# A fused linear-attention and expert layer on one core: a new order of the matrix blocks inside an attention step

## The chip, the cores and the metric

One core of one Trainium2 chip. The metric is device time in microseconds (us) of one execution; less is better. The kernel before was run three times for the median given below.

## The reference, cut to what matters

The layer takes X of 8 sequences with 1,024 tokens of 128 features, normalises each token, and adds three things: the token itself, a causal linear attention with 16 heads of 64, and a top-2-of-8 expert network.

```python
qn = max(norm(q, axis=-1), axis=-1); kn = max(norm(k, axis=-1), axis=-1)   # per head, over the sequence
q, k = q / qn, k / kn
kv  = cumsum(k[..., :, None] * v[..., None, :], axis=2)
num = cumsum(v, axis=2) + einsum('bhnd,bhnde->bhne', q, kv)
den = arange(1, n + 1) + einsum('bhnd,bhnd->bhn', q, cumsum(k, axis=2))
attention = (num / den[..., None]) @ Wo.T + bo
x = x + attention(layernorm(x)) + experts(layernorm(x))    # two best of eight experts per token
```

The change touches the attention part alone.

## The kernel before, in words

The 8,192 tokens are C = 64 chunks of 128 tokens (index g), CB = 8 chunks to a sequence (batch b, position c = g % 8). After a start-up stage, the main loop takes one chunk per step. Each engine has its own instruction stream, written out by hand without loops over addresses, and they meet through semaphores. A last stage runs the expert tiles in a hardware loop; the change leaves it alone.

In a step TensorE works through blocks, each a Python function that issues its matrix products in a row:

- `heads_from(g)` (lines 1388 to 1421): 8 products that bring in the sums of values (line 1401), 64 products of queries with the past state (line 1409), 64 products of scores with values (line 1420). All are 64 rows by 64 columns of the array.
- `outer(g+1)` (line 1435): 64 products of keys with values, the state's increment; 64 by 64.
- `scores` (line 1383): 64 products of keys with queries; 64 by 64.
- `keys(g+2)` (line 1369) and `turn(g)` (line 1446): 16 transposes each, on 64 rows and 128 columns; the first turns keys, the second the finished heads.
- `values(g+2)` (6 products of 512 columns), `project(g-1)` (line 1457, 16 products), `fill` (queries and keys of the next sequence, 24 products of 256 columns), `logits`, `transpose_x`: all on the whole 128 by 128 array. `norms` (line 1322): 8 products on 32 columns of the array.
- Once per sequence: `sums`, `rank`, and at the border (c = 7) `spread(b+1)` (line 1350), which brings the scale of the next sequence's queries and keys.

The order in TensorE's stream, for c from 1 to 6 with a next sequence to prepare, is: heads_from, values, transpose_x, project, outer, keys, scores, norms, fill, logits, turn. In the last sequence fill, norms and logits fall away, so that outer, keys, scores, turn and the next step's heads_from stand behind each other.

Results leave TensorE through eight PSUM banks. `psum_order()` (line 274 on) writes out the order in which the blocks use them; block number n uses bank n % 8, and waits (`wait_bank`) until the block eight places earlier has been read. VectorE (DVE) masks the scores (`mask`, line 928), divides the heads (`heads`, lines 936 to 945), adds the state (`state`, lines 959 and 963), copies fills (line 871), adds the projected chunk (`attended`, line 967), and chooses experts in small linked operations (`choose_first`, `choose_second`, `place_rows`, `place_rest`). ScalarE (ACT) copies keys, values and turned heads (lines 659, 664, 670), scales queries (`scale_q`, line 677), squares and normalises. GpSimd (POOL) scatters tokens to the experts; its waits in `within` pace those transfers by the blocks of TensorE.

At a border the scale goes: `norms`, DVE's `norm_max` and `scale_of` (its last operation writes R, line 913), `spread` on TensorE, `scale_out` on DVE (line 920) with the first half of the queries, `scale_q` on ACT with the other half, then `scores`.

Of the kernel before, what the change touches and what calls it, by code (L numbers as in the profile page):

```python
# [36 lines left out]
def build(nc, x, wkq, wv, wo, bo, rw, gate_up_w, down_head, down_tail, out):  # L37
# [9 lines left out]
    with ctx:  # L47
# [224 lines left out]
        def psum_order():  # L272

            for j in range(2):
                yield from uses_x(j)
            for j in range(NCP):
                yield from uses_fills(j, 0)
                yield from uses_logits(j)
                if j < 2:
                    yield from uses_x(j + 2)  # L280
                if j == 3:
                    yield ("VC", 0)
                if j > 0:
                    yield from uses_norm(j - 1, 1)
                yield from uses_fills(j, 1)
                yield from uses_norm(j, 0)
            yield from uses_V(0)
            yield from uses_norm(3, 1)
            yield from uses_V(1)
            yield from uses_KT(0)  # L290
            yield ("C", 0)
            yield from uses_S(0)
            yield from uses_D(0)
            yield from uses_KT(1)
            for g in range(C):
                b, c = g // CB, g % CB
                G, more = NCP * (b + 1) + c // 2, b < B - 1
                if c == 0 and g > 0:
                    yield ("O", g - 1)
                yield from uses_N(g)  # L300
                if c == CB - 1 and more:
                    yield from uses_norm(G, 0)
                    yield from uses_fills(G, 1)
                    yield from uses_V(g + 2)
                    yield from uses_norm(G, 1)
                    yield ("O", g - 1)
                    yield from uses_T(g)
                    yield ("C", b + 1)
                    yield from uses_D(g + 1)
                    yield from uses_KT(g + 2)  # L310
                    yield from uses_S(g + 1)
                    continue
                if g + 2 < C:
                    yield from uses_V(g + 2)
                if c in (0, 2, 4, 5) and more:
                    yield from uses_x(G + (c == 5))
                if c == 6 and more:
                    yield ("VC", b + 1)
                if c > 0:
                    yield ("O", g - 1)  # L320
                if g + 1 < C:
                    yield from uses_D(g + 1)
                if g + 2 < C:
                    yield from uses_KT(g + 2)
                if c == 0:
                    yield from uses_S(g + 1)
                if c < CB - 2:
                    yield from uses_S(g + 2)
                if c == rank_at(b):
                    yield ("R", b)  # L330
                if more:
                    if c > 0:
                        yield from uses_norm(G - 1 + c % 2, 1 - c % 2)
                    yield from uses_fills(G, c % 2)
                    if c % 2 == 0:
                        yield from uses_logits(G)
                yield from uses_T(g)
            yield ("tile",)
            yield ("O", C - 1)
# [132 lines left out]
        def _(pool):  # L472
# [56 lines left out]
            def within(step, n):  # L529
                if n == 0:  # L530
                    pool.wait_ge(a_N, 2 * step + 1)
                if n == 1:
                    pool.wait_ge(a_V, min(2 * (step + 2) + 2, 2 * C))
                if n == 2:
                    pool.wait_ge(a_O, step)
                if n == 3:
                    pool.wait_ge(a_D, 2 * (step + 1) + 2)
                if n == 4:
                    pool.wait_ge(a_T, step + 1)

            for b in range(B):
# [3 lines left out]
                if b == B - 1:  # L545
# [11 lines left out]
                    pool.wait_ge(s_blank, 7)  # L557
                    step = C - CB + 2
                    for c in range(3):
                        within(step, (0, 1, 3)[c])  # L560
# [20 lines left out]
                for c in range(CB):  # L581
# [11 lines left out]
                    scatter(g, 0)  # L593
                    if c > 0:
                        if b < B - 2 or c % 2 == 0:
                            pool.wait_ge(a_D, 2 * (step + 1) + 2)
# [30 lines left out]
        def _(act):  # L627
# [91 lines left out]
            keys_out(1)  # L719
            normalise(CB)  # L720
            normalise(CB + 1)
            scale_q(0, 2)

            for g in range(C):
                b, c = g // CB, g % CB
                G, more = NCP * (b + 1) + c // 2, b < B - 1
                if c > 0:
                    heads_out(g - 1)
                if c == CB - 1 and more:
                    if b < B - 2:  # L730
# [2 lines left out]
                    for f in range(4, 8):  # L733
                        square(G, f)
                    values_out(g + 2)
                    scale_root(b + 1)
# [4 lines left out]
                    scale_q(b + 1, 2)  # L741
                    continue
                if g + 2 < C:
                    values_out(g + 2)
                if c in (0, 2, 4, 5) and more:
                    x_hi(G + (c == 5))
                if c == rank_at(b):
                    act.wait_ge(s_mm, b + 1)
                    act.activation(mm[:], mm[:], ACT.Exp).then_inc(s_exp, 1)
                if g + 2 < C:  # L750
                    keys_out(g + 2)
                if c + 3 < CB:
                    scale_q(b, c + 3)
# [4 lines left out]
                if c in (1, 3, 4) and more:  # L758
                    n = c + 1 if c < 4 else c + 2
                    normalise(CB * (b + 1) + n)  # L760
                    normalise(CB * (b + 1) + n + 1)
# [55 lines left out]
        def _(dve):  # L817
# [336 lines left out]
            for g in range(C):  # L1154
                b, c = g // CB, g % CB
                G, more = NCP * (b + 1) + c // 2, b < B - 1
                if c == 0 and g > 0:
                    attended(g - 1)
                heads(g)
                if c == CB - 1 and more:  # L1160
                    for f in range(4, 8):
# [1 line left out]
                    norm_max(G, 0)  # L1163
                    norm_max(G, 1)
                    scale_of(b + 1)
                    attended(g - 1)
# [4 lines left out]
                if c in (0, 2, 4) and more:  # L1171
                    x_lo(G)
                if c == 5 and more:
                    x_lo(G + 1)
# [4 lines left out]
                if c == 6 and more:  # L1179
                    values_parts(b + 1)  # L1180
                if c == 0:
                    mask(g + 1)
                if c < CB - 2:
                    mask(g + 2)
                if c == 0 and not more:
                    choose_first(b)
                    choose_second()
                if c == rank_at(b):
                    place_rows(b)
                if more:  # L1190
                    if c > 0:
                        norm_max(G - 1 + c % 2, 1 - c % 2)
# [1 line left out]
                        copy_fill(G, 4 * (c % 2) + f)  # L1194
                    if c % 2 == 0:
                        logits_out(G)
                if c == 5 and more:
                    values_before(b + 1)
                if b < B - 2 and c == 6:
# [77 lines left out]
        def _(pe):  # L1277
# [207 lines left out]
            for g in range(C):  # L1485
                b, c = g // CB, g % CB
                G, more = NCP * (b + 1) + c // 2, b < B - 1
                if c == 0 and g > 0:
                    project(g - 1)
                heads_from(g)  # L1490
                if c == CB - 1 and more:
                    norms(G, 0)
# [1 line left out]
                        fill(G, f)  # L1494
                    values(g + 2)
                    norms(G, 1)
                    project(g - 1)
# [6 lines left out]
                if g + 2 < C:  # L1504
                    values(g + 2)
                if c in (0, 2, 4, 5) and more:
                    transpose_x(G + (c == 5))
                if c == 6 and more:
                    sums(b + 1)
                if c > 0:  # L1510
                    project(g - 1)
                if g + 1 < C:
                    outer(g + 1)
                if g + 2 < C:
                    keys(g + 2)
                if c == 0:
                    scores(g + 1)
                if c < CB - 2:
                    scores(g + 2)
                if c == rank_at(b):  # L1520
                    rank(b)
                if more:
                    if c > 0:
                        norms(G - 1 + c % 2, 1 - c % 2)
# [1 line left out]
                        fill(G, 4 * (c % 2) + f)  # L1526
                    if c % 2 == 0:
                        logits(G)
                turn(g)
            wait_bank(pe, "tile")  # L1530
            pe.wait_ge(f_xt[0], 16)
# [107 lines left out]
```

## Time and profile before

| | |
|---|---|
| median of three runs | 1244.84 us (1240.76 to 1248.43) |
| span of the profiled execution | 1242.8 us |
| TensorE busy | 1160.1 us, 93% of the span |
| TensorE weight loads | 1034.6 us, 83% |
| VectorE busy | 898.1 us, 72% |
| ScalarE busy | 716.8 us, 58% |
| GpSimd busy | 322.8 us, 26% |

The page gives no other time for the profiled execution than its span, which lies within the three runs and 2.0 us under their median. A matrix product appears as two records, its weight load (PEld) and its matmul (PE). Matmuls overlap, and their ends are modelled: the time that a block takes is read from its start to the start of the next block, not from its own length. "issue" as a releaser means that the engine waited for nothing that the profile shows.

### The profile page before, as it was taken

What the parts mean: (1) busy time and instruction counts of PE and PEld (TensorE: products, weight loads), DVE (VectorE), ACT (ScalarE), POOL (GpSimd) and SP (SyncE); (2) the same over time, 40 slices, a digit from 0 to 9 for tenths busy, and PEclk for the clock granted to TensorE, in tenths of its full rate; (3) what the DMA queues carried; (4) which work ended last, traced back from release to release, by engine and by line L of the source; (5) the groups of instructions that cost most, each with busy time, mean ns of one, the idle gap of its engine ahead of it and who ended that gap; (6) DMA issues with size and microseconds to landing.
All of it is one profiled execution on the core that took longest, in us unless ns stands there. A gap on an engine that the chain in (4) does not pass through costs nothing.

```text
span 1242.8 us, 58424 instructions
## 1 busy us (share of the span) xinstructions
PE 1160.1 (93%) x24428; PEld 1034.6 (83%) x24429; DVE 898.1 (72%) x2511; ACT 716.8 (58%) x1700; POOL 322.8 (26%) x459
## 2 busy tenths in 40 slices
PE   6899999999999999999999999999997999999990
PEld 5688888878887888788888878887887999999990
DVE  6888778877887787788878878877883444444445
ACT  5576566646765665656466656656553555555550
POOL 4000111111111111111111111132472555545551
PEclk9999999999999999999999999999997999999995
DMA  7000000000000000000000000001235777777788
GB/s 245 1 4 6 12 12 12 14 12 12 15 12 12 12 17 12 12 12 13 14 12 15 12 12 15 14 21 54 61 105 184 263 266 272 261 270 265 261 299 338
DMA packets 58759, 107.56 MB, mean 87 GB/s; under 512 B 8944, under 2 KB 29552, under 8 KB 58544
## 3 DMA queue, kind: packets, MB, share of 16 engines
q1 hardware_dynamic: 48096, 81.09, 18.9%
q0 software_dynamic: 9152, 19.06, 4.7%
q8 instruction: 178, 2.92, 1.0%
q10 hardware_dynamic: 1296, 4.19, 0.8%
q14 instruction: 37, 0.30, 0.1%
HBM read 28.67 MB, written 24.45 MB: 43 GB/s over the span
## 4 chain that ended last, share of the span: by engine, by line
PE 81%; DVE 10%; issue 3%; POOL 2%; DMA 2%; ACT 1%; SPq 0%; DVEq 0%; POOLq 0%; ACTq 0%
PE bank L1283 12%; PE bank L1285 10%; PE bank L1284 10%; PE bank L1457 8%; PE bank L1569 7%; PE bank L1383 6%; PE bank L1435 5%; PE bank L1322 4%; PE bank L1420 4%; PE bank L1409 4%; PE bank L1369 3%; PE bank L1446 2%; DVE qs L871 2%; PE bank L1401 2%; POOL sorted_tokens L570 1%
## 5 line engine op out<-in xcount | busy, mean ns | idle before, releaser
L515 POOL COPY xn<-meta 128x2 f32<-128x2 f32 x128 | 26.7, 209 | 657.5 <-PE bank L1420 292.8
L1240 DVE TENSOR_TENSOR aT<-bank,aT 128x256 f32<-128x256 f32 (+1 forms) x213 | 90.2, 423 | 146.0 <-ACT aT L786 140.9
L615 POOL DMA_INDIRECT expert_rows<-yt,wdi x142 | 137.3, 967 | 142.5 <-ACT yt L792 120.3
L659 ACT ACTIVATE kn<-bank 128x512 f32<-128x512 f32 x128 | 69.5, 595 | 145.5 <-PE bank L1369 145.5
L1283 PE MATMUL bank<-xTh,Wh 128*128 128x256 f32 x512 | 152.5, 298 | 0.6 <-DVE xs L865 0.6
L677 ACT ACTIVATE qs<-qs,cvec 128x128 f32<-128x128 f32 x480 | 146.1, 394 | 0.2 <-DVE cvec L920 0.2
L1284 PE MATMUL bank<-xTh,Wl 128*128 128x256 f32 x512 | 145.7, 285 | 0.0
L1285 PE MATMUL bank<-xTl,Wh 128*128 128x256 f32 x512 | 145.6, 284 | 0.0
L1283 PEld LDWEIGHTS bank<-xTh,Wh 128*128 128x128 f32 x512 | 98.6, 193 | 47.8 <-issue 44.7
L519 POOL DMA_INDIRECT sorted_tokens<-xn,slot x128 | 124.8, 975 | 52.1 <-POOL xn L515 49.8
L1283 PE MATMUL bank<-xtTh,cw 128*128 128x256 f32 (+1 forms) x426 | 132.3, 311 | 2.1 <-issue 1.8
L1457 PEld LDWEIGHTS bank<-WoT,numT 128*128 128x128 f32 x1024 | 122.4, 194 | 14.1 <-issue 11.9
L664 ACT ACTIVATE vaug<-bank 128x512 f32<-128x512 f32 x128 | 75.3, 596 | 99.2 <-PE bank L1285 94.1
L1457 PE MATMUL bank<-WoT,numT 128*128 128x128 f32 x1024 | 128.8, 279 | 0.2 <-ACT numT L670 0.2
L1285 PE MATMUL bank<-xtTl,cw 128*128 128x256 f32 (+1 forms) x426 | 121.0, 284 | 0.0
L1284 PE MATMUL bank<-xtTh,cw 128*128 128x256 f32 (+1 forms) x426 | 120.7, 283 | 0.0
L945 DVE TENSOR_TENSOR num<-bank,rden 64x256 f32<-64x256 f32 x256 | 108.0, 422 | 8.0
L786 ACT ACTIVATE aT<-bank 128x256 f32<-128x256 f32 (+1 forms) x213 | 81.6, 383 | 52.8 <-PE bank L1285 50.8
L1569 PE MATMUL bank<-dn,aT 128*128 (+1 forms) x864 | 108.9, 276 | 0.9 <-ACT yt L792 0.9
L653 ACT ACTIVATE sq<-qs 128x512 f32<-128x512 f32 x128 | 77.5, 629 | 52.6 <-DVE qs L871 43.7
L928 DVE SCALAR_TENSOR_TENSOR A<-bank,causal 128x512 f32<-128x512 f32 x128 | 81.8, 686 | 35.1 <-PE bank L1383 35.1
L1569 PEld LDWEIGHTS bank<-dn,aT 128*128 128x128 f32 (+1 forms) x864 | 103.3, 192 | 1.2 <-issue 1.1
(216 smaller groups left out, 2683.7 us busy)
## 6 DMA issues: line engine op xcount, KB each, us to landing
cw<-guh SPq DMA_DIRECT2D x71, 352.0 KB
cw<-gul SPq DMA_DIRECT2D x71, 352.0 KB
xt<-sorted_tokens SPq DMA_DIRECT2D x71, 132.0 KB, 2.2
er<-expert_rows SPq DMA_DIRECT2D x15, 512.0 KB, 7.0
xa<-in_x SPq DMA_DIRECT2D x8, 512.0 KB, 10.4
out<-xa ACTq DMA_DIRECT2D x7, 512.0 KB, 5.8
gu<-in_gate_up_w SPq DMA_DIRECT2D x8, 352.0 KB, 3.4
expert_rows<-yt,wdi POOLq DMA_INDIRECT x142, 2.3
```

The source lines that it names most:

```text
L519: pool.indirect_dma_start(xs_d, bass.IndirectOffsetOnAxis(ap=slot[:, g % XR, k:k + 1], axis=0), xn[:, g % XR, :], None).then_inc(c_out[k][ ...
L615: pool.indirect_dma_start(ys_d, bass.IndirectOffsetOnAxis(ap=wdi[:, q:q + 1], axis=0), yt[:, q, :], None).then_inc(f_sc[q], 16)
L677: last = act.activation(q_, q_, ACT.Copy, scale=cvec[:, p:p + 1])
L786: act.activation(aT[0:k, s, t, :], bank[1 + FT * s + t][0:k, 0:W], ACT.Silu).then_inc(f_sl, 1)
L928: dve.scalar_tensor_tensor(A[:, g % 2, par], pbank("S", g, par)[:].rearrange("p (h i) -> p h i", i=DH), 1.0, causal[:].unsqueeze(1).broadc ...
L945: last = dve.tensor_tensor(num[halves(t), 4 * hg:4 * hg + 4, 1, :], v[halves(1 - t), :, 0:DH], rden[halves(1 - t), hg, 1].unsqueeze(2).bro ...
L1240: last = dve.tensor_tensor(a_, bank[1 + FT * s + t][0:k, W:2 * W], a_, ALU.mult)
L1283: pe.matmul(dst, ah, bh, start=start, stop=False)
L1284: pe.matmul(dst, al, bh, start=False, stop=False)
L1285: return pe.matmul(dst, ah, bl, start=False, stop=stop)
L1457: last = pe.matmul(pbank("O", g)[:, 0:D], numT[:, p, :], WoT[:, p, :], start=(p == 0), stop=(p == HP - 1))
L1569: last = pe.matmul(bank[7][:, P * h:P * h + P], aT[0:k, s, t, P * h:P * h + P], dn[0:k, t, bass.ds(ex, 1), :].rearrange("p a f -> p (a f)" ...
```

## The change

For c from 1 to 6 the order of TensorE's blocks becomes: scores(g+1), heads_from(g), outer(g+1), norms, fill, logits, rank, values, transpose_x, sums, project, keys(g+2), turn(g). Scores are made one chunk ahead instead of two. At c = 0 it is: project, heads_from, outer, scores, values, fill, logits, keys, turn. At c = 7 transpose_x is new, and outer stands ahead of spread instead of behind it. The streams of DVE, ACT and the PSUM order follow, POOL's paces are re-tied. The number of products is the same.

```diff
@@ TensorE
                 if c == 0 and g > 0:
                     project(g - 1)
+                if 0 < c < CB - 1:
+                    scores(g + 1)
                 heads_from(g)
                 if c == CB - 1 and more:
...
                     norms(G, 1)
+                    if b < B - 2:
+                        transpose_x(G + 1)
                     project(g - 1)
                     turn(g)
+                    outer(g + 1)
                     spread(b + 1)
-                    outer(g + 1)
                     keys(g + 2)
                     scores(g + 1)
                     continue
-                if g + 2 < C:
-                    values(g + 2)
-                if c in (0, 2, 4, 5) and more:
-                    transpose_x(G + (c == 5))
-                if c == 6 and more:
-                    sums(b + 1)
-                if c > 0:
-                    project(g - 1)
                 if g + 1 < C:
                     outer(g + 1)
-                if g + 2 < C:
-                    keys(g + 2)
                 if c == 0:
                     scores(g + 1)
-                if c < CB - 2:
-                    scores(g + 2)
-                if c == rank_at(b):
-                    rank(b)
+                    if g == 0:
+                        transpose_x(G)
+                    values(g + 2)
                 if more:
...
+                if c == rank_at(b):
+                    rank(b)
+                if c > 0 and g + 2 < C:
+                    values(g + 2)
+                if c in (1, 3, 5) and more:
+                    transpose_x(G + 1)
+                if c == 6 and more:
+                    sums(b + 1)
+                if c > 0:
+                    project(g - 1)
+                if g + 2 < C:
+                    keys(g + 2)
                 turn(g)
@@ ScalarE
                 if c > 0:
+                    if g + 1 < C:
+                        keys_out(g + 1)
                     heads_out(g - 1)
...
+                if c + 2 < CB:
+                    scale_q(b, c + 2)
...
                 if more:
-                    for f in range(4):
+                    for f in range(2):
+                        square(G, 4 * (c % 2) + f)
+                if c > 0 and g + 2 < C:
+                    values_out(g + 2)
+                if c in (1, 3, 5) and more:
+                    x_hi(G + 1)
+                if more:
+                    for f in range(2, 4):
                         square(G, 4 * (c % 2) + f)
@@ VectorE
+                if 0 < c < CB - 1:
+                    mask(g + 1)
                 heads(g)
...
-                if c > 0:
-                    attended(g - 1)
                 if g + 1 < C:
                     state(g + 1)
...
+                if c == rank_at(b):
+                    place_rows(b)
+                if c in (1, 3, 5) and more:
+                    x_lo(G + 1)
+                if c == 6 and more:
+                    values_parts(b + 1)
+                if c > 0:
+                    attended(g - 1)
@@ GpSimd
                         if b < B - 2 or c % 2 == 0:
-                            pool.wait_ge(a_D, 2 * (step + 1) + 2)
+                            pool.wait_ge(a_V, 2 * (step + 2) + 2)
```

The PSUM order is changed in step with TensorE's.

## Rows read from the trace of the kernel before

**Rows 1.** Busy time by engine in the main stage: microseconds (instructions), clock, DMA share.

```profile
core 0: us, PE busy (x) PEld busy (x) DVE busy (x) ACT busy (x) POOL busy (x), PEclk, DMA share, GB/s
80.00:920.00 840.00, 812.34 (x20794) 700.70 (x20796) 681.89 (x1914) 512.97 (x1153) 157.75 (x263) 1.00 0.06 19
```

**Rows 2.** Waits of TensorE, 80 to 855 us: total, times, longest.

```profile
PE bank L1420 <- issue: 8.0, 8, 1.4
...
PE bank L1383 <- issue: 2.4, 4, 1.0
```

**Rows 3.** Timeline of TensorE over one step: start, length, line, count.

```profile
430.42 0.71 PE L1446 MATMUL bank<-ident,num 64*128 64x64 f32 x16
431.06 0.30 PE L1401 MATMUL bank<-VC,sel 64*64 64x260 bf16 x4
...
433.27 0.50 PE L1283 MATMUL bank<-Wvh,xTh 128*128 128x512 f32 x1
433.61 0.39 PE L1284 MATMUL bank<-Wvh,xTl 128*128 128x512 f32 x1
433.84 0.39 PE L1285 MATMUL bank<-Wvl,xTh 128*128 128x512 f32 x1
...
436.86 1.17 PE L1435 MATMUL bank<-vaug,kn 64*64 64x65 f32 x64
437.96 0.71 PE L1369 MATMUL bank<-ident,ks 64*128 64x64 f32 x16
438.60 1.22 PE L1383 MATMUL bank<-qs,ks 64*64 64x64 f32 x64
439.75 1.07 PE L1322 MATMUL bank<-sq,nsel 128*32 128x512 f32 x8
```

**Rows 4.** Timeline of TensorE where two chunks' scores stand together, c = 0.

```profile
410.06 2.17 PE L1383 MATMUL bank<-qs,ks 64*64 64x64 f32 x128
412.16 0.39 PE L1283 MATMUL bank<-xTh,Wh 128*128 128x256 f32 x1
```

**Rows 5.** Busy time by engine over one sequence's eight steps.

```profile
402.18:516.22 114.04, 110.14 (x2773) 95.08 (x2768) 92.53 (x259) 69.87 (x157) 18.59 (x32) 1.00 0.04 13
```

**Rows 6.** DMA queues in those eight steps: packets, MB, share of 16 engines.

```profile
q8 instruction: 22, 0.36, 1.4%
```

**Rows 7.** DMA queues from 416.6 to 419.8 us, the only queue that moved anything.

```profile
q8 instruction: 1, 0.02, 2.5%
```

**Rows 8.** Timeline of TensorE in that stretch.

```profile
419.61 0.56 PE L1420 MATMUL bank<-vaug,A 64*64 64x65 f32 x19 [1.35 <-issue]
```

**Rows 9.** Timeline of TensorE in the last sequence, 874 to 924 us.

```profile
874.04 0.70 PE L1435 MATMUL bank<-vaug,kn 64*64 64x65 f32 x32
...
887.63 0.34 PE L1383 MATMUL bank<-qs,ks 64*64 64x64 f32 x8 [0.36 <-issue]
...
889.73 0.79 PE L1420 MATMUL bank<-vaug,A 64*64 64x65 f32 x29
891.89 0.80 PE L1420 MATMUL bank<-vaug,A 64*64 64x65 f32 x35 [1.37 <-issue]
892.62 0.50 PE L1283 MATMUL bank<-Wvh,xTh 128*128 128x512 f32 x1
...
896.00 1.21 PE L1435 MATMUL bank<-vaug,kn 64*64 64x65 f32 x64
...
923.12 2.02 PE L1457 MATMUL bank<-WoT,numT 128*128 128x128 f32 x16 [0.25 <-ACT numT L670]
```

**Rows 10.** Timeline of TensorE and ScalarE at a border, 510 to 515 us.

```profile
510.89 0.71 PE L1446 MATMUL bank<-ident,num 64*128 64x64 f32 x16
512.00 0.36 PE L1350 MATMUL bank<-R,psel 128*128 128x8 f32 x2 [0.39 <-DVE R L913]
512.62 1.27 ACT L677 ACTIVATE qs<-qs,cvec 128x128 f32<-128x128 f32 x4
514.03 0.96 PE L1383 MATMUL bank<-qs,ks 64*64 64x64 f32 x49
```

**Rows 11.** Busy time by engine in the step c = 4.

```profile
458.11:471.98 13.87, 13.87 (x360) 12.18 (x357) 12.85 (x43) 9.13 (x23) 2.31 (x4) 1.00 0.04 13
```

More of the change, by code:

```diff
@@ L299, in psum_order @@
                     yield ("O", g - 1)
+                if 0 < c < CB - 1:
+                    yield from uses_S(g + 1)
                 yield from uses_N(g)
@@ L305, in psum_order @@
                     yield from uses_norm(G, 1)
+                    if b < B - 2:
+                        yield from uses_x(G + 1)
                     yield ("O", g - 1)
                     yield from uses_T(g)
+                    yield from uses_D(g + 1)
                     yield ("C", b + 1)
-                    yield from uses_D(g + 1)
                     yield from uses_KT(g + 2)
@@ L312, in psum_order @@
                     continue
-                if g + 2 < C:
-                    yield from uses_V(g + 2)
-                if c in (0, 2, 4, 5) and more:
-                    yield from uses_x(G + (c == 5))
-                if c == 6 and more:
-                    yield ("VC", b + 1)
-                if c > 0:
-                    yield ("O", g - 1)
                 if g + 1 < C:
                     yield from uses_D(g + 1)
-                if g + 2 < C:
-                    yield from uses_KT(g + 2)
                 if c == 0:
                     yield from uses_S(g + 1)
-                if c < CB - 2:
-                    yield from uses_S(g + 2)
-                if c == rank_at(b):
-                    yield ("R", b)
+                    if g == 0:
+                        yield from uses_x(G)
+                    yield from uses_V(g + 2)
                 if more:
@@ L336, in psum_order @@
                         yield from uses_logits(G)
+                if c == rank_at(b):
+                    yield ("R", b)
+                if c > 0 and g + 2 < C:
+                    yield from uses_V(g + 2)
+                if c in (1, 3, 5) and more:
+                    yield from uses_x(G + 1)
+                if c == 6 and more:
+                    yield ("VC", b + 1)
+                if c > 0:
+                    yield ("O", g - 1)
+                if g + 2 < C:
+                    yield from uses_KT(g + 2)
                 yield from uses_T(g)
@@ L532, in within @@
                 if n == 1:
+                    pool.wait_ge(a_D, min(2 * (step + 1) + 2, 2 * C))
+                if n == 2:
                     pool.wait_ge(a_V, min(2 * (step + 2) + 2, 2 * C))
-                if n == 2:
+                if n == 3:
                     pool.wait_ge(a_O, step)
-                if n == 3:
-                    pool.wait_ge(a_D, 2 * (step + 1) + 2)
                 if n == 4:
@@ L559, in _ @@
                     for c in range(3):
-                        within(step, (0, 1, 3)[c])
+                        within(step, (0, 2, 3)[c])
                         put_meta(b * CB + c, 0)
@@ L721, in _ @@
             normalise(CB + 1)
-            scale_q(0, 2)
             for g in range(C):
@@ L740, in _ @@
                     scale_q(b + 1, 1)
-                    scale_q(b + 1, 2)
                     continue
-                if g + 2 < C:
-                    values_out(g + 2)
[L745 to L753, printed above, removed]
+                if c + 2 < CB:
+                    scale_q(b, c + 2)
+                if c == 0:
+                    if g == 0:
+                        x_hi(G)
+                    values_out(g + 2)
+                if c in (1, 3, 5) and more:
+                    normalise(CB * (b + 1) + c + 1)
+                    normalise(CB * (b + 1) + c + 2)
                 if c == 5 and b < B - 2:
@@ L757, in _ @@
                     act.preload_act_table(ACT.Sqrt)
[L758 to L761, printed above, removed]
+                if c == rank_at(b):
+                    act.wait_ge(s_mm, b + 1)
+                    act.activation(mm[:], mm[:], ACT.Exp).then_inc(s_exp, 1)
                 if more:
-                    for f in range(4):
+                    for f in range(2):
[3 more added lines that the diff above has]
+                if c in (1, 3, 5) and more:
+                    x_hi(G + 1)
+                if more:
+                    for f in range(2, 4):
                         square(G, 4 * (c % 2) + f)
@@ L1165, in _ @@
                     scale_of(b + 1)
+                    if b < B - 2:
+                        x_lo(G + 1)
                     attended(g - 1)
@@ L1170, in _ @@
                     continue
[L1171 to L1174, printed above, removed]
-                if c > 0:
-                    attended(g - 1)
                 if g + 1 < C:
                     state(g + 1)
-                if c == 6 and more:
-                    values_parts(b + 1)
                 if c == 0:
                     mask(g + 1)
-                if c < CB - 2:
-                    mask(g + 2)
+                    if g == 0:
+                        x_lo(G)
                 if c == 0 and not more:
@@ L1196, in _ @@
                         logits_out(G)
+                if c == rank_at(b):
+                    place_rows(b)
+                if c in (1, 3, 5) and more:
+                    x_lo(G + 1)
+                if c == 6 and more:
+                    values_parts(b + 1)
+                if c > 0:
+                    attended(g - 1)
                 if c == 5 and more:
@@ L1489, in _ @@
                     project(g - 1)
+                if 0 < c < CB - 1:
+                    scores(g + 1)
                 heads_from(g)
@@ L1503, in _ @@
                     continue
-                if g + 2 < C:
-                    values(g + 2)
-                if c in (0, 2, 4, 5) and more:
-                    transpose_x(G + (c == 5))
-                if c == 6 and more:
-                    sums(b + 1)
-                if c > 0:
-                    project(g - 1)
                 if g + 1 < C:
                     outer(g + 1)
-                if g + 2 < C:
-                    keys(g + 2)
                 if c == 0:
                     scores(g + 1)
-                if c < CB - 2:
-                    scores(g + 2)
-                if c == rank_at(b):
-                    rank(b)
+                    if g == 0:
+                        transpose_x(G)
+                    values(g + 2)
                 if more:
@@ L1528, in _ @@
                         logits(G)
+                if c == rank_at(b):
+                    rank(b)
+                if c > 0 and g + 2 < C:
+                    values(g + 2)
+                if c in (1, 3, 5) and more:
+                    transpose_x(G + 1)
+                if c == 6 and more:
+                    sums(b + 1)
+                if c > 0:
+                    project(g - 1)
+                if g + 2 < C:
+                    keys(g + 2)
                 turn(g)
```

5 lines of the change are left out of this document (2 added, 3 removed).

## The prediction

> **What bounds the kernel now.** I read the stages first. From 80 to 920 us, the main loop that the change reorders, TensorE is busy 812 of 840 us at a granted clock of 1.00 (2.4 GHz), VectorE 682, ScalarE 513 [rows 1]. So TensorE sets the pace, and VectorE, at 81%, is close behind it. Next I read what TensorE waits for between 80 and 855 us. No engine and no bank stands high in the list. The waits that matter are in mid-block, in L1420 (8 times, 8.0 us) and L1383 (4 times, 2.4 us), and their releaser is "issue" [rows 2]: the engine waited for nothing that the profile ties to data. Third, the timeline gives the price of each block of a clean step, from start to start: turn 0.64 us, heads_from 2.21, outer 1.10, keys 0.64, scores 1.15 [rows 3]. What the change can alter on TensorE is then only two things: what it costs to go from one kind of block to another, and the waits named "issue".
>
> What is "issue" here? Over one sequence TensorE has 2,773 matmuls and 2,768 weight loads on record, 5,541 instructions [rows 5], and the queue that carries instructions brought 22 packets, 0.36 MB [rows 6]: 16 KB each, one packet for 252 recorded instructions, 256 with the semaphore waits that a busy row leaves out. In the stretch around the gap of 1.35 us at 419.61 that packet is all that any queue moved [rows 7, 8]. The gaps also keep that distance. In the last sequence one gap ends at 887.63; then come 8 scores, the 16 of turn, the first 72 of heads_from and 29 of L1420, 125 products or 250 instructions, and the next gap ends at 891.89 [rows 9]. I read this as a stream that arrives in blocks of 256: TensorE starves when it eats a block faster than the next one comes. Where blocks are large (fill, values, project) 256 instructions last many microseconds. In the 64 by 64 blocks a product takes some 16 ns, and 128 products last about 2.1 us.
>
> The Trainium skill has this mechanism, in "Runtime: NRT & Kernel Launch", section "Instruction fetch mechanics": the stream is refilled in blocks of 256 instructions while the current one runs, and the page holds that the refill stays hidden, since dispatch is slower than the fill. The trace agrees on the block [rows 5, 6] and disagrees on the hiding, where small products run [rows 8, 9]. By the page's rule term 2 below would be nothing, which is the first rival.
>
> **Term 1: fewer switches on TensorE, a gain.** Before, a step with fills passes between kinds of block eight times: turn to heads, heads to values, project to outer, outer to keys, keys to scores, scores to norms, norms to fill, fill or logits to turn. After it is four: turn to scores, outer to norms, norms to fill, project to keys. The price: 128 scores in a row take 412.16 - 410.06 = 2.10 us [rows 4], 16.4 ns each, so 64 would take 1.05; standing alone they take 1.15 [rows 3]. One switch is 0.10 us. An upper bound is 2 x 1.15 - 2.10 = 0.20, a lower one half of my value. Entering values from a 64 by 64 block has another cost: its first product holds the engine 0.34 us, the next 0.23 [rows 3]; that 0.11 goes. A step saves 4 x 0.10 + 0.11 = 0.51 us; 42 steps (c = 1 to 6 of seven sequences) make 21 us. At c = 0 seven switches become three, 8 x 0.4 = 3; in six steps of the last sequence six become three and the 0.11 goes, 6 x 0.41 = 2.5. Sum: -27 us, between -11 and -48.
>
> **Term 2: the instruction stream, a loss.** After, keys, turn, scores, heads_from and outer stand behind each other: 16 + 16 + 64 + 136 + 64 = 296 products, over 592 instructions, more than two blocks of 256, in 5.7 us. Before, the two dense runs of a step are turn with heads_from (152 products) and outer with keys and scores (144), each little longer than one block, so that a block rarely lies wholly in one. The trace of before holds the new run already: in the last sequence, without fills, outer, keys, scores, turn and heads_from stand together, the same 296. From 874.04 to 923.12 us are five such runs and four pairs of values and project; a pair is 896.00 - 892.62 = 3.38 us [rows 9]. (49.08 - 4 x 3.38) / 5 = 7.11 us a run, against 1.10 + 0.64 + 1.15 + 0.64 + 2.21 = 5.74 clean [rows 3]: 1.37 us too long. One rank (0.13) and one late numT (0.25, [rows 9]) are in it once, some short wait for VectorE may be too; I take 1.2 for the stream. Before, the middle steps lose 8.0 + 2.4 = 10.4 us in 12 gaps [rows 2], over 775 / 114 x 8 = 54 steps: 0.19. The difference is 1.0 us, for 42 steps 42 us. At c = 0 heads_from, outer and scores make 264 products. A block starts inside a run in as many places as the run has instructions beyond 256: 272 there, 336 in the long run, so 1.2 x 272 / 336 = 0.97, less the 0.19; 8 x 0.78 = 6 us. The last sequence has the run before and after. Sum: +48 us. Bounds: nothing, if the stream keeps up in the new order; and, if every run starved twice at the longest gap of rows 9, 2 x 1.37 - 0.19 = 2.55 us a step, 107 + 6 = +113. I stay by the mean of the five runs, since they hold the same products.
>
> **Term 3: the border, a small loss.** Before, spread waits 0.39 us for R [rows 10], then outer and keys (1.10 + 0.64) lie between it and scores, which start 2.03 us after it. ScalarE's half of the scaled queries ends at 513.89, 1.89 us after spread began [rows 10]. So scores are almost released by keys and by the scale at once. After, outer (1.10) fills spread's wait: spread starts at turn's start + 0.64 + 1.10 = 1.74 instead of 512.00 - 510.89 = 1.11, 0.63 later, and only keys is left to cover 1.89 us. Scores start at 1.74 + 1.89 = 3.63 after turn instead of 3.14: +0.5 us, seven borders, +3.5 us. Bounds: -3 (the wait for R goes and nothing comes of it) and +7. The moved transpose_x is 2 products either way. x_lo now stands ahead of scale_out on VectorE, and fits in while spread waits for outer.
>
> **Term 4: VectorE and the others, nothing.** mask(g+1) now stands first and attended(g-1) behind the fills' copies, so VectorE waits for project near the step's end, and the small operations of expert choice come after that. The step c = 4 of before shows 12.85 of 13.87 us busy on VectorE [rows 11], and a clean step of after would be half a microsecond shorter. If VectorE is late by over a microsecond, outer's second half waits: its third and fourth bank were those of the scores eight places earlier, which mask must have read. I put this at 1 us (an estimate, twice what the step gets shorter) for the step after place_rest, six times, 6 us, if TensorE ran clean. Term 2 makes the steps longer than they were, so I cost it at nothing. ScalarE's squares, keys_out and scale_q have 39% of idle time [rows 1] and run a step ahead of their readers; POOL's scatters and the weight DMAs off SP are paced by the blocks and nobody in the loop waits for them.
>
> **The sum.** -27 + 48 + 3.5 = +24.5 on the profiled span of 1242.8 gives 1267.3. The runs' median is 2.0 us above that span: about 1269 us.
>
> **The rivals.** First, faster: the stream is refilled in time after all, by the rule of the page named above. What speaks for it: many blocks of before fall into dense runs without a gap, mostly where slow blocks came just ahead, and project now stands ahead of the run. Against it: the last sequence has project ahead of its run too, and loses 1.37 us each time [rows 3, 9]. Then term 1 stands alone with the border and VectorE's lateness: 1244.8 - 27 + 3.5 + 6 = 1227 us. It decides from a loss of under 0.2 us a run. Chance 0.14. Second, a draw: keys and turn, with 20 ns an instruction instead of 8, now stand at the head of the run, and where they delay the eating the loss is only 0.5 us a step more: 42 x 0.5 + 3 = 24, and 24 - 27 + 3.5 = 0.5, 1245 us. Chance 0.19. Third, worse: each run starves twice, as the one that ends at 892.62 did, with 0.36 and 1.37 [rows 9]: (1.73 - 0.19) x 42 + 6 = 71 us, and -27 + 71 + 3.5 = +47.5, 1292 us. Chance 0.11. That the blocks don't come together as written (a bank wait splitting scores, heads and outer) is the VectorE case of term 4: it would cost the gain of term 1 and bring no stream stalls, near 1250 us; it is in the draw.
>
> **The numbers.** My forecast has 0.56. The range is 1236 to 1295: down to most of the draw, up past the third rival, to term 2 at about 1.6 us a step. A difference of 1% (12 us) is about what a measurement of this kernel can tell. Slower by over 1%: 0.67 (the forecast above 1257, and the third rival); within 1%: 0.19 (the draw); faster by over 1%: 0.14 (the first rival).
>
> **What would show it.** Right: in the middle steps TensorE's waits by "issue" rise from some 10 us to 40 or more, sit within L1383, L1409, L1420 and L1435, one or two a step, 250 instructions apart; a clean run of scores, heads_from and outer is 0.3 us shorter than the blocks' sum before; values start without the 0.34; at the border scores wait for ScalarE by about a microsecond. Wrong: runs of 296 products without gaps, which would give the first rival; or waits for masks and states on VectorE at outer, which would make it the bound.

## The result, and the profile after

The changed kernel takes 1288.63 us (median of four runs, 1288.03 to 1296.05); the kernel before, run beside it, 1243.46. The ratio is 1.038 [1.0342, 1.0417]. The forecast was 1269 us in a range of 1236 to 1295: the direction and the mechanism came as forecast; two terms of the sum were mis-sized, term 2 above all.

The page of the changed kernel: span, busy time by engine, and the shares of the chain that ended last.

```profile
span 1287.0 us, 58424 instructions
...
PE 1149.7 (89%) x24428; PEld 1031.7 (80%) x24429; DVE 887.7 (69%) x2511; ACT 709.0 (55%) x1700; POOL 320.9 (25%) x459
...
PE 80%; DVE 8%; issue 7%; DMA 2%; POOL 1%; ACT 1%; SPq 0%; DVEq 0%; POOLq 0%; ACTq 0%
```

TensorE has the same number of products and is busy 10.4 us less than the 1160.1 of before, but idle 54.6 us more (1287.0 - 1149.7 = 137.3 against 1242.8 - 1160.1 = 82.7). The change took work off TensorE and gave it more waiting. One sequence of eight steps, from project to project, answers to [rows 5], with the instruction queue's row for the same stretch under it.

```profile
422.08:540.58 118.50, 108.33 (x2774) 94.51 (x2768) 91.28 (x259) 69.02 (x159) 18.41 (x32) 1.00 0.04 12
```

```profile
q8 instruction: 22, 0.36, 1.2%
```

The sequence is 4.46 us longer at the same clock, with TensorE busy 1.81 us less; 22 packets of instructions arrive, as before [rows 6]. VectorE and ScalarE are busy a little less in a longer time, so neither has become the bound. What TensorE waits for in the main stage, 80 to 890 us, answers to [rows 2] (L1396 is now the scores, L1422 and L1433 heads_from, L1448 outer):

```profile
PE bank L1433 <- issue: 26.1, 25, 1.7
PE bank L1448 <- issue: 25.3, 18, 1.9
PE bank L1396 <- DVE st L970: 6.1, 6, 1.0
...
PE bank L1422 <- issue: 5.0, 8, 1.2
...
PE bank L1396 <- issue: 2.2, 4, 0.8
```

Waits named "issue" inside the small products sum to 58.6 us in 55 gaps, against 10.4 in 12 [rows 2]. Over the whole span they are:

```profile
PE bank L1448 <- issue: 31.5, 23, 1.9
PE bank L1433 <- issue: 29.2, 28, 1.7
...
PE bank L1422 <- issue: 8.0, 10, 1.6
...
PE bank L1396 <- issue: 3.3, 5, 1.0
```

That is 72.0 us in 66 gaps: the 58.6, 2.3 in the first chunks ahead of 80 us, and the rest in the last sequence, past 890 us. In the kernel before the whole span has 16.8 us in 20:

```profile
PE bank L1420 <- issue: 11.9, 11, 1.4
...
PE bank L1383 <- issue: 3.4, 6, 1.0
...
PE bank L1409 <- issue: 0.8, 2, 0.5
PE bank L1446 <- issue: 0.7, 1, 0.7
```

The next view is one long run, TensorE's timeline at c = 1 of the fourth sequence, to be read beside [rows 3].

```profile
434.62 0.72 PE L1382 MATMUL bank<-ident,ks 64*128 64x64 f32 x16
435.17 0.66 PE L1459 MATMUL bank<-ident,num 64*128 64x64 f32 x16
435.76 1.16 PE L1396 MATMUL bank<-qs,ks 64*64 64x64 f32 x64
436.74 0.29 PE L1414 MATMUL bank<-VC,sel 64*64 64x260 bf16 x4
...
437.90 0.88 PE L1433 MATMUL bank<-vaug,A 64*64 64x65 f32 x45
440.44 0.51 PE L1433 MATMUL bank<-vaug,A 64*64 64x65 f32 x18 [1.66 <-issue]
...
441.86 0.64 PE L1335 MATMUL bank<-sq,nsel 128*32 128x512 f32 x4
```

From keys to norms it takes 7.24 us. In a stretch without a gap 63 products of L1433 take 0.93 us (346.48 to 347.41 in the step shown under term 2), 14.8 ns each, so 45 take 0.67 us. But the row before the gap lasts until 440.44, 2.54 us: 1.87 us are lost from start to start (the records show 1.66, since a matmul's end is modelled). Without the gap the five blocks take 5.37 us, against 5.74 in [rows 3]. The gap sits between two products of one block, with no bank and no operand between them.

### The profile page after: what moved, and what is told of

Same layout as the page of the kernel before. It is cut to its first block, busy times and chain, and to the rows that moved or that the text cites. A ratio compares the mean times of both kernels' runs of the same rounds, so it can differ in the third digit from the quotient of the medians.

```text
span 1287.0 us, 58424 instructions
## 1 busy us (share of the span) xinstructions
PE 1149.7 (89%) x24428; PEld 1031.7 (80%) x24429; DVE 887.7 (69%) x2511; ACT 709.0 (55%) x1700; POOL 320.9 (25%) x459
## 4 chain that ended last, share of the span: by engine, by line
PE 80%; DVE 8%; issue 7%; DMA 2%; POOL 1%; ACT 1%; SPq 0%; DVEq 0%; POOLq 0%; ACTq 0%
PE bank L1296 11%; PE bank L1298 10%; PE bank L1297 10%; PE bank L1470 9%; PE bank L1587 7%; PE bank L1396 5%; PE bank L1448 5%; PE bank L1433 5%; PE bank L1335 4%; PE bank L1422 4%; PE bank L1382 3%; PE bank L1459 2%; DVE qs L882 2%; PE bank L1567 1%; PE bank L1414 1%
## 5 line engine op out<-in xcount | busy, mean ns | idle before, releaser
L520 POOL COPY xn<-meta 128x2 f32<-128x2 f32 x128 | 25.3, 198 | 698.6 <-PE bank L1433 395.3
L620 POOL DMA_INDIRECT expert_rows<-yt,wdi x142 | 137.3, 967 | 141.8 <-ACT yt L803 119.2
L658 ACT ACTIVATE sq<-ks 128x512 f32<-128x512 f32 x128 | 76.7, 628 | 139.0 <-DVE ks L882 132.0
L1448 PE MATMUL bank<-vaug,kn 64*64 64x65 f32 x3840 | 84.8, 223 | 32.0 <-issue 31.5
L1433 PE MATMUL bank<-vaug,A 64*64 64x65 f32 x4096 | 83.1, 219 | 29.3 <-issue 29.2
```

The lines of the kernel that those rows point to most:

```text
L620: pool.indirect_dma_start(ys_d, bass.IndirectOffsetOnAxis(ap=wdi[:, q:q + 1], axis=0), yt[:, q, :], None).then_inc(f_sc[q], 16)
L658: act.activation(sq[:, f % 4], src[:, G % NCP, 2 * (f % 4):2 * (f % 4) + 2, :].rearrange("p h i -> p (h i)"), ACT.Square).then_inc(e_sq, 1)
L1433: last = pe.matmul(at_(hg, par, t, i), A[r, g % 2, par, 4 * hg + i, :], vaug[r, g % 2, par, 4 * hg + i, :], start=False, stop=(i == 3))
L1448: last = pe.matmul(pbank("D", g, t, hg)[halves(par), V1 * i:V1 * i + V1], kn[r, par, 4 * hg + i, :], vaug[r, g % 2, par, 4 * hg + i, :], s ...
```

## The experiments

Each ratio is against the kernel before, run beside it on the same chip.

**Move the block boundaries.** 64 superfluous transposes in the start-up shift every later instruction of TensorE's stream by 128 places.

```diff
 # keys(g), in the changed kernel
-                for p in range(HP):
+                for p in [n for n in range(HP) for _ in range(5 if g == 1 else 1)]:
```

> The changed kernel with 64 more transposes (128 instructions) in one block of the start-up, so that every later instruction stands 128 places further on; the main loop is the same. Stream theory: the time stays within 1% of the changed kernel (1288.6 us, plus some 2 us for the 64 products), but each gap named issue moves with the block boundary: the gap that stands behind 45 products of L1433 in the step c = 1 of the fourth sequence comes 64 products earlier, behind 13 of the last 32 products of L1422, or, where that block began among slow products, disappears there and comes 64 later, within L1448. The sum of the gaps stays at 60 to 80 us. Dependence theory (VectorE, banks, masks): a gap stands where the wait is written, so all gaps stay at their lines and counts.

Measured: 1.0369 [1.0342, 1.0395]. The same run as above, in this kernel's timeline:

```profile
431.56 0.41 PE L1422 MATMUL bank<-st,qs 64*64 64x65 f32 x13
432.84 0.51 PE L1422 MATMUL bank<-st,qs 64*64 64x65 f32 x18 [0.87 <-issue]
...
434.12 0.81 PE L1448 MATMUL bank<-vaug,kn 64*64 64x65 f32 x40
436.56 0.57 PE L1448 MATMUL bank<-vaug,kn 64*64 64x65 f32 x21 [1.63 <-issue]
```

In the changed kernel the gap stood behind 64 + 4 + 32 + 4 + 32 + 45 = 181 products from the first score; here it stands behind 64 + 4 + 32 + 4 + 13 = 117, which is 64 products, 128 instructions, earlier. A second gap now falls into the run, 126 products (252 recorded instructions) behind the first. The data, the banks and the order are the same, so a wait for a result cannot be the cause: the gap goes with the count of instructions. Over the whole span the gaps of this run sum to 61.9 us in 64, within the 60 to 80 expected, but 7 to 10 us less than in the two profiles of the changed kernel (72.0, and 68.8 when it ran again). So how much the same order loses seems to depend also on where the blocks of 256 begin; the measured times do not tell the kernels apart.

**The border alone, both ways.** In the changed kernel spread goes back ahead of outer; in the kernel before outer goes ahead of spread. The PSUM order follows in each.

```diff
 # e2_old_border, in the changed kernel
                     turn(g)
-                    outer(g + 1)
                     spread(b + 1)
+                    outer(g + 1)
 # e3_new_border, in the kernel before
                     turn(g)
-                    spread(b + 1)
                     outer(g + 1)
+                    spread(b + 1)
```

> The changed kernel with spread ahead of outer again at the border, as before. Stream theory: 7 borders give back some 0.65 us each, 4.5 us: about 1284 us; scores' wait of 1.0 us for VectorE's state at the border goes, spread waits 0.4 us again. Border theory (the loss of 45 us comes from the border): near 1245 us.

> The kernel before with outer ahead of spread at the border, and nothing else changed. Stream theory: 7 x 0.65 us slower, about 1248 us (ratio 1.004). Border theory: 1280 us or more.

Measured: 1.0327 [1.0311, 1.0342] for the first, some 7 us less than the changed kernel by the two ratios (0.0053 x 1240; their intervals touch) where 4.5 was expected, and spread waits for R again, though 0.2 us a time and not 0.4; 1.0014 [1.0003, 1.0025] for the second, +1.8 us of 1238.53. The border is a small part of the 45 us in both. In the second kernel's waits of TensorE, whole span, a row appears that the kernel before does not have:

```profile
PE bank L1383 <- DVE st L959: 7.1, 7, 1.0
```

The releaser that this row names is taken up under term 3.

**Keys next to turn, the rest as before.** In the kernel before keys move behind logits, directly ahead of turn; outer and scores then stand together. ScalarE copies keys one step later. The dense runs are then 168 products (keys, turn, heads_from) and 128 (outer, scores).

```diff
                     outer(g + 1)
-                if g + 2 < C:
-                    keys(g + 2)
...
+                if g + 2 < C:
+                    keys(g + 2)
                 turn(g)
```

> The kernel before with keys moved behind the fills, next to turn, so that outer and scores stand together; nothing else of the change. Dense runs: outer with scores 128 products (one block), keys with turn and heads 168 of which the first 32 are slow. Switches a step 6 instead of 8. Stream theory: 42 x 0.2 = 8 us gained, up to 4 us of it given back where keys, turn and heads outrun the stream: 1235 to 1241 us (ratio 0.993 to 0.998). Dependence theory: keys come later by most of a step, so outer waits for ScalarE's copy of them: 1250 us or more.

> The kernel of keys beside turn once more, beside the one with the cut, on the same chip. Both theories: ratio to before 0.989 to 0.993.

Measured: 1226.99 us, 0.9909 [0.9894, 0.9925], and again 1231.88, 0.9908 [0.9893, 0.9923]: faster than both kernels. TensorE's waits, 80 to 870 us, of the first run:

```profile
PE bank L1420 <- issue: 9.2, 14, 1.3
...
PE bank L1383 <- issue: 2.8, 5, 1.2
...
PE bank L1446 <- issue: 1.3, 1, 1.3
```

They sum to 13.3 us, close to the 10.4 of [rows 2]. Two switches are gone in each of 48 steps (c = 0 to 5 of eight sequences) and one at c = 6 of seven sequences, 103 in all; the gain of 11.5 us in the first run (1238.53 to 1226.99) is 0.11 us each.

**One switch alone.** In the kernel before keys and scores change places, so that scores follow outer directly and keys stand next to the whole-array blocks: one switch less a step, two in the last sequence, where no fills separate the blocks.

```diff
-                if g + 2 < C:
-                    keys(g + 2)
...
                 if c < CB - 2:
                     scores(g + 2)
+                if g + 2 < C:
+                    keys(g + 2)
```

> The kernel before with keys and scores swapped, so that outer and scores stand together and only keys stands between scores and norms; one switch a step less, the dense run the same 144 products. Both theories: 42 x 0.10 to 0.13 us, 4 to 5.5 us faster than before (ratio 0.996). It prices a switch alone.

Measured: 0.9959 [0.9945, 0.9974], -5.1 us of 1241.69. Over 42 + 2 x 6 = 54 switches that is 0.09 us each, 0.06 to 0.13 by the interval. The price in term 1 holds.

**Cut the long run.** In the changed kernel values, transpose_x, sums and project move between heads_from and outer; VectorE, ScalarE and the PSUM order follow. The longest run is then 232 products instead of 296.

```diff
                 heads_from(g)
...
+                if c > 0 and g + 2 < C:
+                    values(g + 2)
+                if c in (1, 3, 5) and more:
+                    transpose_x(G + 1)
+                if c == 6 and more:
+                    sums(b + 1)
+                if c > 0:
+                    project(g - 1)
                 if g + 1 < C:
                     outer(g + 1)
```

> The changed kernel with its long run cut in the middle: values, transpose_x, sums and project stand between heads_from and outer again (c = 1 to 6), so that the runs are keys, turn, scores, heads (232 products) and outer alone (64). Scores one chunk ahead, the border and the POOL paces stay as changed. Stream theory: the places in which a whole block of 256 instructions lies in the run fall from 336 to 208 of 256 a step; the gaps of the middle steps fall from 67 to some 40 us, and two switches a step come back (42 x 0.31 = 13 us): some 14 us faster than the changed kernel. Dependence theory (scores one chunk ahead, mask first): no faster than the changed kernel, slower by the switches, 1300 us.

> The changed kernel again, beside the others on this chip. Both theories: ratio to before 1.034 to 1.042.

Measured on one chip: 1259.5 us, 1.0146 [1.0125, 1.0168], against 1290.62, 1.0389 [1.0361, 1.0416], for the changed kernel run again. The cut gives back 31 us, twice what was expected. TensorE's waits in the cut kernel, 80 to 870 us (L1430 and L1419 are heads_from, L1393 scores):

```profile
PE bank L1430 <- issue: 25.1, 25, 1.4
...
PE bank L1419 <- issue: 5.2, 8, 1.1
...
PE bank L1393 <- issue: 2.1, 4, 0.9
```

The gaps in heads_from are nearly as before the cut (25.1 of 26.1, 5.2 of 5.0, 2.1 of 2.2 us). What went is the row of outer, 25.3 us in 18 gaps: slow blocks now stand ahead of it. The added switches cost less than I had put down for them.

**The long run without the change's order.** In the kernel before values, sums and project move behind the fills, which makes a run of the same 296 products in the order turn, heads_from, outer, keys, scores. VectorE's and ScalarE's parts follow.

```diff
-                if g + 2 < C:
-                    values(g + 2)
...
-                if c > 0:
-                    project(g - 1)
                 if g + 1 < C:
                     outer(g + 1)
...
+                if g + 2 < C:
+                    values(g + 2)
...
+                if c > 0:
+                    project(g - 1)
                 turn(g)
```

> The kernel before with values, sums and project moved behind the fills, nothing else of the change: turn, heads_from, (transpose_x, 2 products, at c = 0, 2, 4, 5), outer, keys and scores stand behind each other, 296 products, scores still two chunks ahead, mask not first, the old border. Stream theory: gaps of the middle steps rise from 10 us to 50 or more, less 2 switches in the steps without transpose_x and 0.11 in all: 25 to 45 us slower than before (ratio 1.02 to 1.036). Dependence theory: within 1% of before, since none of the moved waits of the change is in it.

Measured: 1310.9 us, 1.0565 [1.0542, 1.0588], +69 us, and every expectation missed. TensorE's waits, 80 to 870 us (L1386 is scores, L1372 keys, L1438 outer, L1423 heads_from):

```profile
PE bank L1386 <- DVE num L948: 21.4, 27, 1.0
PE bank L1438 <- issue: 13.4, 16, 1.5
PE bank L1386 <- issue: 10.7, 19, 1.2
PE bank L1372 <- DVE num L944: 8.5, 16, 0.8
...
PE bank L1423 <- issue: 4.7, 6, 1.0
```

Two causes stand beside each other. The stream costs 28.8 us instead of 10.4, less than the same products cost in the changed kernel. And 29.9 us go into waits for banks, since VectorE is still dividing the heads when keys and scores ask for the places that those held. In the changed kernel scores come first and VectorE masks them first, and these waits are absent from its list. The rest of the 69 us is not assigned to a row.

**Cut the last sequence too.** On top of keys next to turn, project stands between scores and keys in the last sequence, where no fills separate the blocks.

```diff
-                if c > 0:
+                if c > 0 and more:
                     project(g - 1)
...
                     rank(b)
+                if c > 0 and not more:
+                    project(g - 1)
```

> The kernel of keys beside turn, and in the last sequence project moved between scores and keys, which cuts its run of 296 products into 128 (outer, scores) and 168 (keys, turn, heads). It adds a switch in each of these six steps, 6 x 0.11 = 0.7 us. Stream theory: the gaps of the last sequence fall from some 9 us to 3, so some 5 us faster than the kernel of keys beside turn (ratio to before 0.987). If only switches counted: 0.7 us slower than it (0.992).

Measured: 1231.52 us, 0.9904 [0.9887, 0.9921], against 0.9908 for keys next to turn alone on the same chip: nothing gained, and the expected 0.987 lies outside the interval. From 800 to 940 us both kernels show 6.2 us of issue waits, in other blocks. Why shorter runs keep their gaps here was not settled; its few steps hold few block boundaries, and any new order moves each of them.

## Why the forecast was right in direction and short in size

**Term 1, switches, -27: the price held, the sum came out smaller.** Its price of 0.10 us is 0.09 by the swap and 0.11 by keys next to turn. That is in part luck: the 128 scores of [rows 4] also end in a switch, so that 2 x 1.15 - 2.10 = 0.20, my upper bound, is what these rows give for one. The clean blocks from keys to norms are 0.37 us shorter, as above. Scores, heads_from and outer alone take 441.86 - 435.76 - 1.87 = 4.23 us instead of 4.46 [rows 3], 0.23 shorter where I had said 0.3. The 0.11 at the entry of values is gone, as the timeline at 411.88 us shows: the first product holds the engine 0.24 us, where it was 0.34 [rows 3].

```profile
411.88 0.40 PE L1296 MATMUL bank<-Wvh,xTh 128*128 128x512 f32 x1
412.12 0.40 PE L1297 MATMUL bank<-Wvh,xTl 128*128 128x512 f32 x1
```

The sum of -27 is not found again in the balance of the two profiled executions. The span grew by 44.2 us. The gaps of the stream make about 64 of it (term 2) and the border 4.4 (7.2 us of new waits at scores, less 2.8 that spread no longer waits), while all other waits with a named releaser fell from 29.4 to 24.1. That leaves about -19 for the switches, an estimate from these rows, inside the bounds of -11 to -48. Which part of the 27 is missing, no run here shows.

**Term 2, the stream, +48: right in kind, too small.** This is the step that missed most. Over the whole span the issue waits rose by 72.0 - 16.8 = 55.2 us in the records. Each gap is really some 0.2 us longer than its record, by the run above and the step below, so the 46 added gaps bring some 9 us more: about 64, an estimate from these rows, 16 more than forecast. Most of it lies in the main stage, 48.2 us in the records and 57 with the correction. The rest lies where I had put nothing: the last sequence, which "has the run before and after", went from 5.8 to 10.9 us in the records, and the first chunks ahead of 80 us from 0.7 to 2.3.

Why it was too small: I took the mean of five runs of the last sequence of before, "since they hold the same products". Five are few for a price that scatters so: the run at 884.49 lasts 8.13 us, the one at 896.00 5.92 and has no gap at all. And a shift alone changed the sum by 7 to 10 us in the first experiment. The order differs too. In the last sequence of before, keys stand in the middle and turn behind scores, blocks whose instructions take about 20 ns instead of 8. In the new order keys and turn come first and 264 products of 64 by 64 follow without a slower one. Where two boundaries fall into that stretch, as in eight of the 41 long runs of the main stage, the second gap lies 126 products behind the first and is the longer each time. The step c = 3 of the third sequence shows it in TensorE's timeline:

```profile
344.53 0.30 PE L1422 MATMUL bank<-st,qs 64*64 64x65 f32 x6
346.07 0.62 PE L1422 MATMUL bank<-st,qs 64*64 64x65 f32 x26 [1.24 <-issue]
346.48 1.11 PE L1433 MATMUL bank<-vaug,A 64*64 64x65 f32 x63
347.41 0.22 PE L1448 MATMUL bank<-vaug,kn 64*64 64x65 f32 x1
347.41 0.22 PE L1433 MATMUL bank<-vaug,A 64*64 64x65 f32 x1
347.42 0.76 PE L1448 MATMUL bank<-vaug,kn 64*64 64x65 f32 x35
350.05 0.68 PE L1448 MATMUL bank<-vaug,kn 64*64 64x65 f32 x28 [1.87 <-issue]
```

26 + 63 + 1 + 1 + 35 = 126 products lie from one gap to the next. From resumption to resumption are 3.98 us; the 126 products themselves take about 1.9 (91 of them 347.42 - 346.07 = 1.35 us, the 35 of outer some 0.57). The cut experiment says the same by another way: with slow blocks ahead of outer the gaps in outer go, 25 us, and those in heads_from stay. One price for the whole run left out that where the slow blocks stand in it counts. How the 16 us divide among order, placement and the few runs is not shown.

By the rule of the Trainium skill, "Runtime: NRT & Kernel Launch", section "Instruction fetch mechanics", the refill stays hidden behind the current block, and term 2 would be nothing. The trace disagrees, with the 58.6 us above, and the shift shows that it is the stream that these gaps follow. The first rival falls with it. The third rival's time, 1292, came out nearer than mine, but not its reason: 55 gaps in the 810 / 118.50 x 8 = 55 steps of that stretch are one a step. Most long runs still have one gap; the gaps are longer than I had priced them. The draw falls too: keys and turn at the head did not delay the eating enough.

**Term 3, the border, +3.5: held, though the page names another releaser.** The border of the changed kernel, TensorE, ScalarE and VectorE, beside [rows 10]:

```profile
417.20 0.71 PE L1459 MATMUL bank<-ident,num 64*128 64x64 f32 x16
...
418.94 0.39 PE L1363 MATMUL bank<-R,psel 128*128 128x8 f32 x2
...
419.57 1.28 ACT L682 ACTIVATE qs<-qs,cvec 128x128 f32<-128x128 f32 x4 [0.53 <-DVE cvec L931]
420.18 0.76 DVE L970 COPY st<-bank 128x260 f32<-128x260 f32 x2
```

Spread starts 1.74 us after turn, as worked out, and ScalarE's half ends 1.91 us after spread, where 1.89 was forecast. TensorE's own timeline then gives the scores:

```profile
420.99 1.16 PE L1396 MATMUL bank<-qs,ks 64*64 64x64 f32 x64 [1.02 <-DVE st L970]
```

They start 3.79 us after turn, where 3.63 was forecast and 3.14 stood before. The releaser named is VectorE's copy of the state, since the scores' second bank is the one that outer's first products filled. But the wait asks for two things, ScalarE's scaled queries and the first of the two copies, and the row names the signal that came last. By the single records of the trace that first copy ended at 420.60, ScalarE's last scaling at 420.85, TensorE's record of the wait starts at 420.88, and the second copy ended only at 420.93. At all seven borders that record starts 0.04 us behind ScalarE's end and 0.05 ahead of the second copy's. So ScalarE releases the scores, as forecast. By the two border experiments the part is worth 2 to 7 us.

**Term 4, VectorE, nothing: held.** No wait for masks or divided heads stands high in the main stage's list. The long run in the old order shows what that rests on: there such waits took 30 us.

## What to carry to other kernels

Putting like blocks together saves some 0.1 us a switch here, but it pays only while a dense run of small products stays near one block of 256 instructions (here 256 and 336; at 592 it lost); count the instructions between two slow blocks before merging. Where the run is longer, put a slow block (whole-array products) into its middle: that gave 31 of the 49 us back. A merge that keeps the runs at 168 and 128 products, keys next to turn and scores behind outer, has that saving without the added gaps and is 0.9% faster than the kernel before. Even there the last sequence kept its 6.2 us when its run was cut.

## What was unexpected of the hardware

The length of a gap depends on what came before it, not on its block alone. The profile's DMA line of the changed kernel from 343 to 351 us (40 slices of 0.2 us) and its queue rows:

```profile
DMA  0030000000000000000000020000000900000000
...
q0 software_dynamic: 32, 0.07, 2.6%
q8 instruction: 2, 0.03, 1.7%
```

The two instruction packets stand in the slices from 343.4 and 347.6 us; by their records they start at 343.50 and 347.74 (the burst at 349.2 is the scatter of tokens on the other queue). TensorE resumes at 346.07 and 350.05, 2.6 and 2.3 us behind them. This delay is nearly the same everywhere: of the 68 gaps of over 0.3 us between 60 and 975 us, eight in ten end 2.2 to 2.8 us after the last such packet started, with a median of 2.4; the kernel before, the shifted and the cut kernel give 2.4 to 2.5. What varies is how much TensorE still has to do when the packet starts: 1.1 us ahead of the first gap here, 0.2 ahead of the second. The second packet started 1.7 us after TensorE had entered the block before, so the two neighbouring blocks took 4.0 us; the other seven pairs of the main stage took 3.4 to 4.0. With 1.9 us of products in between, that leaves 2.1 us, of which the records show 1.87. What sets the delay between packet and resumption, no run here shows.
